# Copy of turned q and k in two halves, and one product ahead of another copy

### Which function is being tuned?

```python
def _layer(x, ...):
    h = shift_token(x)
    q, k, v = split(h @ wqkv, 3)
    q, k = rotary_xpos(l2norm(q) * qs, l2norm(k) * ksc)
    o = local_attention(q, k, v)       # softmax(mask(q k^T)) v, window 64
    x = x + o @ wo
    h = shift_token(x)
    h = (h - mean(h)) / sqrt(var(h) + 1e-05) * lg + lb
    a, g = split(h @ w1 + b1, 2)       # up and gate, 341 wide each
    return x + (a * gelu(g)) @ w2 + b2
```

### Which lines change?

The copy of turned q and k by ScalarE becomes two copies of one bank each, each waiting only for the four transposes of its bank, and the transposes of the probabilities wait for one bank at a time. The counts of the two semaphores are doubled to fit. On VectorE the third product of up and gelu now stands ahead of the copy of the turned probabilities in the turn, instead of behind it.

```diff
@@ normalise (GpSimd)
-            at_least(pool, t_ready, n)
+            at_least(pool, t_ready, 2 * n)
@@ scores
-            pe.wait_ge(t_copied, n + 1)
+            pe.wait_ge(t_copied, 2 * n + 2)
@@ transpose_qk
-            mm.then_inc(t_ready, 1)
+                mm.then_inc(t_ready, 1)
@@ transpose_p
-            pe.wait_ge(t_copied, min(t - LAG_T + 1, NS))
             at_least(pe, o_normed, n)
             for half in range(2):
+                pe.wait_ge(t_copied, min(2 * (t - LAG_T) + 1 + half, 2 * NS))
@@ copy_qk (ScalarE)
-        def copy_qk(n):
-            act.wait_ge(t_ready, n + 1)
+        def copy_qk(n, banks):
             at_least(act, s_mm, n)
-            act.activation(qkT[:, :, :].rearrange("p n d -> p (n d)"), ps[:, X:X + 2, :].rearrange("s n d -> s (n d)"),
-                           ACT.Copy).then_inc(t_copied, 1)
+            if banks == 1:
+                for half in range(2):
+                    act.wait_ge(t_ready, 2 * n + 1 + half)
+                    act.activation(qkT[:, half, :], ps[:, X + half, :], ACT.Copy).then_inc(t_copied, 1)
+            else:
...
-                copy_qk(n)
+                copy_qk(n, 1)
@@ turns of VectorE
             g = tile_in(t, 2)
             if g is not None:
                 scaled(g)
+            g = tile_in(t, 5)
+            if g is not None:
+                product(g, 2)
             n = in_turn(t, LAG_PT)
             if n is not None:
                 copy_p(n)
...
                 product(g, 1)
-            g = tile_in(t, 5)
-            if g is not None:
-                product(g, 2)
             n = in_turn(t, LAG_S)
```

More of the change, by code:

```diff
@@ L1528, in exps @@
                 e.then_inc(exp_done, 1)
-        def copy_qk(n):
-            act.wait_ge(t_ready, n + 1)
+        def copy_qk(n, banks):
             at_least(act, s_mm, n)
-            act.activation(qkT[:, :, :].rearrange("p n d -> p (n d)"), ps[:, X:X + 2, :].rearrange("s n d -> s (n d)"),
-                           ACT.Copy).then_inc(t_copied, 1)
+            if banks == 1:
[3 more added lines that the diff above has]
+            else:
+                act.wait_ge(t_ready, 2 * n + 2)
+                act.activation(qkT[:, :, :].rearrange("p n d -> p (n d)"), ps[:, X:X + 2, :].rearrange("s n d -> s (n d)"),
+                               ACT.Copy).then_inc(t_copied, 2)
         def copy_o(n):
```

### What does the profiler show before the change?

The page is one execution under the profiler, slowest core; times in us unless marked ns, Lnnn a source line. Parts: engine busy times, 40 slices in busy tenths (PEclk is TensorE's granted clock), DMA queues, the critical chain, the costliest instruction groups (busy, mean ns, idle before and its releaser), DMA issues. The chain is left out here.

```text
span 1670.4 us, 26406 instructions
## 1 busy us (share of the span) xinstructions
PE 1547.4 (93%) x8784; PEld 1247.1 (75%) x8784; DVE 1221.5 (73%) x1852; ACT 1071.1 (64%) x2044; POOL 1038.8 (62%) x798
## 2 busy tenths in 40 slices
PE   7999999999999993999994799999999999999986
PEld 6888888888887882777772687777777777877773
DVE  6777777787777774677773777788777887777862
ACT  4555555555555551566662678777778787787773
POOL 4353357534834556366654889877778878788730
PEclk9999999999999997899995999999999999999998
DMA  7435223121321202355553100000000000000000
GB/s 209 177 128 201 100 77 99 59 85 63 96 77 56 72 27 59 118 154 161 163 177 82 32 1 1 1 1 2 1 1 2 1 1 2 7 7 8 8 7 19
DMA packets 93433, 106.24 MB, mean 64 GB/s; under 512 B 12746, under 2 KB 74676, under 8 KB 92020
## 3 DMA queue, kind: packets, MB, share of 16 engines
q1 hardware_dynamic: 80772, 75.59, 14.1%
q0 software_dynamic: 8304, 26.88, 5.1%
q10 hardware_dynamic: 4224, 2.10, 0.5%
HBM read 69.08 MB, written 35.46 MB: 63 GB/s over the span
## 5 line engine op out<-in xcount | busy, mean ns | idle before, releaser
L492 PE MATMUL ps<-xl,whi 128*128 128x512 f32 x898 | 333.6, 401 | 1.7 <-DVE xl L991 1.7
L681 ACT ACTIVATE hh<-ps 128x512 fp32r<-128x512 f32 x288 | 172.3, 598 | 252.5 <-DVE ps L775 252.5
L780 DVE TENSOR_TENSOR hl<-ps,hh 128x512 fp32r<-128x512 f32 x288 | 199.2, 692 | 122.4 <-ACT hh L681 118.0
L492 PE MATMUL ps<-xh,whi 128*128 128x512 f32 x576 | 233.0, 405 | 5.9 <-DVE hl L780 3.1
L419 POOL TENSOR_TENSOR zT<-zT,m_buf 128x512 f32<-128x512 f32 x64 | 82.9, 1295 | 246.5 <-DVE m_buf L786 246.1
L492 PE MATMUL ps<-xh,wlo 128*128 128x512 f32 x576 | 227.2, 394 | 0.0
L775 DVE TENSOR_TENSOR ps<-s_buf,ps 128x512 f32<-128x512 f32 x288 | 199.8, 694 | 27.7 <-PE ps L492 23.4
L1200 POOL TENSOR_TENSOR wbig<-wbig 128x1024 f32<-128x1024 f32 x64 | 151.8, 2372 | 104.5 <-issue 76.8
L492 PEld LDWEIGHTS ps<-xl,whi 128*128 128x128 f32 x898 | 166.9, 190 | 34.2 <-issue 2.0
L1204 POOL TENSOR_TENSOR rr<-ssm,minus_half 128x16 f32<-128x16 f32 x64 | 187.8, 2934 | 5.3
L675 ACT ACTIVATE s_buf<-ps 128x512 f32<-128x512 f32 x288 | 172.2, 598 | 22.2 <-PE ps L492 22.2
(11 more groups left out here) (204 smaller groups left out, 3518.1 us busy)
## 6 DMA issues: line engine op xcount, KB each, us to landing
slot_rows<-wbig SPq DMA_DIRECT2D x10, 1690.0 KB, 7.9
wlo<-low_w POOLq DMA_DIRECT2D x23, 704.0 KB, 4.6
stage<-L_cond_Wg SPq DMA_DIRECT2D x32, 256.0 KB, 2.7
stage<-L_cond_Wu SPq DMA_DIRECT2D x32, 256.0 KB, 3.0
stage<-L_cond_Wd SPq DMA_DIRECT2D x32, 256.0 KB, 4.1
stage<-slot_rows SPq DMA_DIRECT2D x23, 260.0 KB, 4.2
low_w<-low SPq DMA_DIRECT2D x16, 256.0 KB, 4.4
zT<-x SPq DMA_DIRECT2D x8, 256.0 KB, 5.5
```

The costliest lines, as they stand in the source:

```text
L492: mm = pe.matmul(out, lhs[0:rows, cols], rhs, start=start and k == 0, stop=stop and k == 2)
L681: act.activation(hh[:, c, :], ps[:, U[c % 2], :], ACT.Copy).then_inc(hi_ready, 1)
L780: dve.tensor_tensor(hl[:, c, :], ps[:, U[c % 2], :], hh[:, c, :].bitcast(F32), ALU.subtract).then_inc(lo_ready, 1)
```

### What were the times without the change?

| what | value |
|---|---|
| median time | 1671.77 us |
| the profiled execution: time, span | 1672.13 us, 1670.4 us |
| busy over the span: PE, DVE, ACT, POOL | 1547.4, 1221.5, 1071.1, 1038.8 us |
| window 1100 to 1300 us: PE, DVE, ACT, POOL busy | 192.38, 158.28, 158.72, 155.04 us of 200 |
| granted TensorE clock in that window | 1.00 |

### What did the forecast say?

TensorE was taken to bound the transformer. Divided copy 14 us plus product's move 9.5, less 4.5 coming back, made 19 us saved: 1653 us predicted, range 1645 to 1664.

### Did it help?

Change in run time: -1.7%.

The kernel after took 1645.43 us (median of 4 runs, 1642.33 to 1646.83) against 1672.84 us of the kernel before beside it (1671.74 to 1674.32). The ratio is 0.9833, with a 95% interval of 0.9815 to 0.9851: 27.4 us or 1.7% faster, nearer 28 by the ratio. One further run of the kernel before, at a mean granted clock of 0.743, took 2087.03 us and enters no ratio here.

A forecast was written before the change was run, and what follows sets the result against it.

The forecast's parts named there:

- What bounds the kernel, and where the two waits are: Transformer: TensorE bounds; its two largest waits are for the probabilities' transposes (0.72 us) and the variance's last product (0.64 us).
- the gain of the divided copy: Before the transposes of the probabilities: TensorE's 0.72 us wait goes in one turn of four, about 14 us over the stage.
- The product in front of VectorE's copy: Variance's wait for the last product: the product ends 0.69 us sooner, covering 0.64 us each, about 9.5 us over 15 tiles.
- What comes back: After the variance: rotation ends 0.2 us later, TensorE wants its banks sooner; about 0.3 us a period, 4 to 5 us.
- ScalarE's added time: ScalarE's copy of q and k: two copies of 0.60 us instead of 1.02, 0.18 us in each of 64 turns.
- The way to "slower": ScalarE's added 0.18 us on the path in all 64 turns, freed waits back behind late rotations: about 1683 us, chance 0.05.

### Why the time fell by more than was forecast

The forecast was 1653 us, 19 us faster, with a range of 1645 to 1664. The ratio times 1671.77 us gives 1643.9 us, 1.1 below that range; the median of 1645.43 us sits at its edge.

**The main cause of the measured 27.4 us** is the divided copy. TensorE bounds the transformer (481 of 500 us busy from 1100 to 1600 us). It stood before the transposes of the probabilities in every turn (a turn is one step of the pipeline of samples, of 10 to 12 us, and four turns make a period) until ScalarE had copied q and k out of the same two PSUM banks. On the idle time of its weight loads that was 30.3 us in the stage, and with the divided copy 3.8 us. The second cause is the wait of the variance for VectorE's last product, 11.8 us before and 1.4 after. With the divided copy alone the kernel took 1649.27 us, with the product's move alone 1659.35 us, with both 1645.43 us.

**What bounds the kernel, and where the two waits are: held.** Both waits went in the steady turns, and no other engine took the place of TensorE, which is now busy for 495 of the same 500 us.

**The step that failed: the gain of the divided copy, "So the 0.72 us go, in one turn of four", put at 14 us.** The mechanism was right and the term was sized too small: on the weight loads it is 26.5 us. Less what was to come back, the forecast had 9.5 us for the divided copy, and alone it saves 24. I counted only the turn in which ScalarE stood idle before the copy. I read the waits off the matmuls, whose modelled ends hide short gaps, and the waiting view gave 22 waits in 640 us, 12.5 us together. The weight loads show 0.22, 0.24, 0.36 and 0.93 us in the four turns of a period, 1.75 us instead of 0.72. (The Trainium skill, Perfetto Trace Analysis, "Tensor Engine Instruction (MATMUL, LD_WEIGHTS)", says that the profiler estimates the end of a matmul from the instruction and does not observe it. The traces agree: before the same transposes the matmuls show 17.8 us of idle time and the weight loads 30.3. With both waits and what comes back, a period is shorter by 1.52 us on the matmuls and by 1.85 on the weight loads; measured are 1.79.) The window explains a smaller part: it began at 1000 us, and 3.8 of the 17.8 us lie before it. With the copy divided only in the turn with the idle ScalarE the kernel took 1660.55 us, 15 us more than with all four divided. About 5 of the 15 come from a slower form of that kernel's undivided copies (0.34 us a period). The other three turns are worth 0.43 us a period, about 7 us, and the turn that I had counted 0.49: of its wait of 0.93 us 0.17 stayed, as ScalarE started 0.76 us after the first transpose of q and k and not 0.56, and 0.27 came back as a wait for the rotation.

**The product in front of VectorE's copy: held, and worth more by itself.** Forecast 9.5 us for the variance's wait, 10.4 measured on the weight loads. Alone the move saved 13.7 us, 0.87 a period; on top of the divided copy it saved 0.28 a period. VectorE's copy of the turned probabilities didn't become a wait of TensorE in the steady turns.

**What comes back: one place right, one missed, and half the size.** Forecast 4 to 5 us, measured 9.0. After the variance, TensorE was to wait for VectorE's rotation of the next q and k, which still reads the PSUM banks that the down projection wants. This wait came as forecast, 0.27 us a period. The other half I had missed: in the turn with the variance ScalarE copies the turned output of attention right behind q and k and one exponential. TensorE, freed of 0.36 us before the transposes, waits 0.26 us for that copy instead. So in this turn the division gained next to nothing.

**ScalarE's added time: not as priced.** I charged 0.18 us a turn, two copies of 0.60 us for one of 1.02. The two together took 1.05 to 1.09 us, since the second starts before the first has ended, so the cost is 0.03 to 0.07 us. (By the Trainium skill, ScalarE: Activation LUTs, "What ACT_TABLE_LOAD costs", activations back to back overlap by about 93 ns; two of 0.59 us in 1.08 us is an overlap of 0.10, which agrees.) The way to "slower" needed 0.18 us in all 64 turns, so it was as good as shut.

**Which half of the division does it.** The division lets ScalarE start after four transposes and gives the first bank back after half a copy. With the early start taken out a period of 42.11 us grew by 0.16 us, with the early hand-back taken out by 0.50 us. Without the division at all (the product's move alone) it is 0.92 us longer. The hand-back is the larger half: with it alone, TensorE waits before the transposes in only one of the four turns. These are periods of one profiled execution each; the median of the kernel without the early start, 1653.67 us, is 8.2 us above 1645.43 where 0.16 us a period make 2.6, and why its opening turns were longer is open.

### What carries over to other kernels?

Where a full engine takes over a buffer that another has to empty, look for its wait in every turn, and on TensorE read it from the weight loads as well as from the matmuls. Here three waits of 0.22 to 0.36 us, which hardly show in a list of the longest waits, were worth 0.43 us a period, nearly as much as the 0.49 of the one that does. Emptying the buffer bank by bank, with the consumer waiting for each bank by itself, costs little where two copies in a row overlap (0.03 to 0.07 us here). Two changes that shorten waits in neighbouring turns need not add up: here 2.38 us a period apart, 1.79 together.

### What did the runs show of the hardware that was not expected?

The longer runs of a kernel were mostly those with the lower mean granted clock. The kernel with ScalarE waiting for both banks took 1646.33 us at 0.975 and 1652.76 to 1656.70 at 0.970 to 0.972; the one with TensorE waiting took 1650.56 and 1650.80 at 0.977 and 0.978 and 1659.12 at 0.970. In the profiled executions of the kernel with ScalarE waiting and of the kernel after, the difference stands in the opening turns of the transformer. The window 900 to 1100 us (busy time of PE, PEld, DVE, ACT and POOL with instruction counts, granted clock, DMA share, GB/s), of the kernel after:

```profile
900.00:1100.00 200.00, 178.44 (x1294) 149.78 (x1293) 148.89 (x204) 147.97 (x340) 169.29 (x129) 0.96 0.05 13
```

and of the kernel in which ScalarE waits for both banks:

```profile
900.00:1100.00 200.00, 177.28 (x1256) 148.74 (x1257) 147.88 (x200) 141.43 (x329) 164.56 (x126) 0.93 0.04 12
```

One ran 1294 matmuls at 0.96, the other 1256 at 0.93; from 1100 to 1600 us both had 1.00. In this window TensorE still waits for samples to be prepared (8.8 us for `zT` in the kernel after, 7.9 in the other). The clock alone doesn't account for the longer opening: the kernel with the divided copy alone had 0.92 in this window and took 109.4 us from the first projection to the first variance, against 114.1 us at 0.93. Why the clock is granted differently there, and what lengthens the opening, stays open. A difference of 2 to 3 us between two of these kernels can't be told from four runs each; the length of a period shows it, as far as one profiled execution can.
